# Local attention with keys and values kept in SBUF, and weighted values summed by VectorE and TensorE

## The diff under test

Keys and values no longer go through DRAM. Tile i now holds token position i in its lower 64 partitions and position i + 34 in its upper 64, so that the six keys of a step are six neighbouring tiles; ScalarE copies the projected keys and values of a tile from PSUM into a ring of ten slots in SBUF. Where six slots wrap round the end of the ring, a VectorE operation over them is issued in two pieces. The two positions at the seam between the halves come from an extra halo tile, which is normalised and projected once more, and from two copies held back to the last step. The embedding runs one tile per step in place of two in the first steps, in the order of EMB, and its output is copied to SBUF by half tiles. All loops of this part are unrolled.

The values are multiplied with the key outermost and the 16 channels of a head innermost (before: the key innermost). In place of VectorE's reduction over six keys, VectorE adds the products of keys 3 to 5 to those of keys 0 to 2, and TensorE sums the three that are left while it transposes: per 128 columns it does three matmuls against the identity that accumulate in PSUM, where there was one transpose. VectorE does the values of step j - 1 in step j, and the residual adds of step j - 2; the weights have two buffers.

```diff
+EMB = (0, 17, 16, 1, 18) + tuple(range(2, 16))
+HALO = 2
+SLOTS = 10
+LAST = NT - 1
+
+
+def turn_of(i):
+
+    return i if i < HALO else i + 1
+
+
+def tile_of(a):
+
+    return a if a < HALO else None if a == HALO else a - 1
...
+def pieces(j):
+
+    first = 2 * j % SLOTS
+    n = min(KV6, SLOTS - first)
+    return [(0, n, first)] + ([(n, KV6, 0)] if n < KV6 else [])
...
-        qkv = [carve(ab, 128, 3 * D) for s in range(2)]
+        kv = carve(ab, 128, SLOTS, 2 * D)
+        qs = [carve(ab, 128, 2, D) for s in range(2)]
+        later = carve(ab, 128, 2, 2 * D)
...
-        kvw = [carve(ab, 128, KV6, 2 * D) for s in range(2)]
-        qw = [carve(ab, 128, 2, D) for s in range(2)]
-        prod = carve(ab, 128, 2 * KV6 * D)
+        prod = carve(ab, 128, 2, KV6, D)
+        wval = carve(ab, 128, 2, KV6, D)
         sc = sb("sc", [128, 2, H, KV6])
         smax = sb("smax", [128, 2, 32])
         ew = sb("ew", [128, 2, 32, 4])
         esum = sb("esum", [128, 2, 32])
         erec = sb("erec", [128, 2, 32])
-        w6 = sb("w6", [128, 32, KV6])
-        ow = [carve(ab, 128, 2, D) for s in range(2)]
-        w_in = [sem(f"w_in{s}") for s in range(2)]
-        w_done, w_sub, w_exp, w_o = (sem(n) for n in ("w_done", "w_sub", "w_exp", "w_o"))
+        w6 = [sb(f"w6{s}", [128, 32, KV6]) for s in range(2)]
...
-            def load_w(j, s, last=False):
-
-                sp.wait_ge(a_st[0], 32 * (j + 2))
-                sp.wait_ge(a_st[1], 32 * (j + (1 if last else 2)))
-                apart(sp)
-                need(sp, w_done, j - 1)
-                apart(sp)
-                for h in range(2):
-                    sp.dma_start(kvw[s][h * B:(h + 1) * B], qkv_v[:, bass.ds(4 * j + 2 * h, KV6), D:3 * D])\
-                      .then_inc(w_in[s], 16)
...
+            def gather(i):
+
+                j, q = i // 2, i % 2
+                pe.wait_ge(w_av, j + 1)
+                pe.wait_ge(a_xnT, turn_of(min(2 * j + 7, LAST - 1)) + 1)
+                need(pe, l_oT, i - 1)
+                for c in range(KC):
+                    for k in range(KV6 // 2):
+                        last = pe.matmul(psT[q][:, c * 128:(c + 1) * 128], wval[:, q, k, c * 128:(c + 1) * 128], ident[:],
+                                         start=(k == 0), stop=(k == KV6 // 2 - 1))
+                last.then_inc(l_tr, 1)
+
+            def l_project(i):
+                j, q = i // 2, i % 2
+                pe.wait_ge(l_oT, i + 1)
+                pe.wait_ge(a_h0, min(j + 10, len(EMB)))
+                need(pe, l_h1, i - 1)
+                for c in range(KC):
+                    pe.matmul(psE[q], oT[q][:, c * 128:(c + 1) * 128], wout_sb[:, c, :], start=(c == 0), stop=False)
+                edge = 0 if j == 0 else 2 if j == WT - 1 else 1
+                pe.matmul(psE[q], cnt_sb[:, edge, :], bout_sb[:], start=False, stop=True).then_inc(l_mm, 1)
...
+            for j in range(WT + 2):
+                if j == 2:
                     pe.wait_ge(s_const, 16 * len(CONSTS))
-                if not (isinstance(j, int) and j < 1):
-
-                    pe.wait_ge(a_h0, min(2 * j + 8, ET) if isinstance(j, int) else (2 * j + 8 if patches else ET))
-                    l_part(j - 1, 1 - s)
-                for n in range(normed):
-                    turn(2 * j + 6 + n, n)
-                for n in range(normed):
-                    project(2 * j + 6 + n, n)
-                for n in range(patches):
-                    embed(2 * j + 8 + n, n)
-            steps(pe, step)
-            l_part(WT - 1, 0)
+                done = [2 * (j - 2), 2 * (j - 2) + 1] if j >= 2 else []
+                for i in done:
+                    gather(i)
+                for i in new_tiles(j, 4):
+                    turn(turn_of(i), j)
+                for i in new_tiles(j, 4):
+                    project(turn_of(i))
+                if j + 7 < len(EMB):
+                    embed(j + 7, j)
+                for i in done:
+                    l_project(i)
...
+            def qkv_out(a):
+                s, i = a % 2, tile_of(a)
+                ps = bank[4 + 2 * s]
+                act.wait_ge(a_mm, a + 1)
+                if i is None:
+                    act.copy(kv[B:2 * B, 0, :], ps[0:B, :])
+                    act.copy(kv[B:2 * B, 1, :], ps[B:2 * B, :]).then_inc(a_qkv, 1)
+                    return
+                need(act, w_qk, i // 2 - 1)
+                act.copy(qs[i // 2 % 2][:, i % 2, :], bank[5 + 2 * s][:, 0:D])
+                if i < 2:
+                    act.copy(later[0:B, i, :], ps[B:2 * B, :])
+                need(act, w_av, (i - 8) // 2 + 1 if i >= SLOTS else 0)
+                act.copy(kv[:, (i + 2) % SLOTS, :], ps[:, :]).then_inc(a_qkv, 1)
...
+            cw = Chain(dve, w_ch, 4)
+            cv = Chain(dve, w_cv, 1)
+
+            def w_scores(j):
                 cw.tile(j)
-
-                dve.wait_ge(w_in[s], ((j - s) // 2 + 1) * 64 if isinstance(j, int) else (j - s) * 32 + 64)
-                kk = kvw[s][:, :, 0:D]
-                pv = prod.rearrange("p (q k n) -> p q k n", q=2, k=KV6)
-                cw(v.tensor_tensor(pv, qw[s].unsqueeze(2).to_broadcast([128, 2, KV6, D]),
-                                   kk.unsqueeze(1).to_broadcast([128, 2, KV6, D]), ALU.mult))
+                if j == 0:
+                    dve.wait_ge(s_ring, 1)
+                if j == WT - 1:
+                    dve.wait_ge(w_edge, 1)
+                dve.wait_ge(a_qkv, turn_of(min(2 * j + 3, LAST - 1)) + 1)
+                for lo, hi, first in pieces(j):
...
+                    last = v.tensor_tensor(prod[:, :, lo:hi, :], qs[j % 2].unsqueeze(2).to_broadcast(shape),
+                                           kv[:, first:first + hi - lo, 0:D].unsqueeze(1).to_broadcast(shape), ALU.mult)
+                last.then_inc(w_qk, 1)
+                dve.wait_ge(w_qk, j + 1)
                 cw(v.tensor_reduce(sc[:].rearrange("p q h k -> p q k h"),
-                                   prod.rearrange("p (q k h d) -> p q k h d", q=2, k=KV6, h=H), AX.X, ALU.add))
-
+                                   prod.rearrange("p q k (h d) -> p q k h d", h=H), AX.X, ALU.add))
+                need(dve, w_wt, j)
...
+            def w_values(j):
+                cv.tile(j)
                 dve.wait_ge(w_wt, j + 1)
-                need(dve, l_tr, 2 * j - 2)
+                need(dve, l_tr, 2 * j)
                 for q in range(2):
-                    pq = prod[:, q * KV6 * D:(q + 1) * KV6 * D].rearrange("p (h d k) -> p h d k", h=H, d=HD)
-                    vv = kvw[s][:, :, D:2 * D].rearrange("p k (h d) -> p h d k", h=H)
-                    wv_ = w6[:, q * H:(q + 1) * H, :].unsqueeze(2).to_broadcast([128, H, HD, KV6])
-                    last = v.tensor_tensor(pq, vv, wv_, ALU.mult)
-                cw(last)
-                v.tensor_reduce(ow[s][:].rearrange("p q n -> p (q n)"),
-                                prod.rearrange("p (n k) -> p n k", k=KV6), AX.X, ALU.add).then_inc(w_o, 1)
-                dve.wait_ge(w_o, j + 1)
-                dve.sem_inc(w_done, 1)
-            def step(j, s, normed, patches):
-                def l_adds():
-                    if not (isinstance(j, int) and j < 1):
-                        l_add(2 * j - 2, 0)
-                        l_add(2 * j - 1, 1)
-
-                def stats():
-                    if isinstance(j, int) and j == 6:
-                        dve.wait_ge(a_txt, 32)
-                    for n in range(normed):
-                        i = 2 * j + 6 + n
-                        a_stats(i, n, i < ET if isinstance(j, int) else patches > 0)
-
-                w_tile(j, s, l_adds, stats)
-            steps(dve, step)
-            l_add(2 * WT - 2, 0)
-            l_add(2 * WT - 1, 1)
-
-            cl.tile(NT - 1)
-            l_stats(NT - 1, 0)
+                    for lo, hi, first in pieces(j):
+                        weight = w6[j % 2][:, q * H:(q + 1) * H, lo:hi].rearrange("p h k -> p k h").unsqueeze(3)
+                        last = v.tensor_tensor(wval[:, q, lo:hi, :].rearrange("p k (h d) -> p k h d", h=H),
+                                               kv[:, first:first + hi - lo, D:2 * D]
+                                               .rearrange("p k (h d) -> p k h d", h=H),
+                                               weight.to_broadcast([128, hi - lo, H, HD]), ALU.mult)
+                cv(last)
+                v.tensor_tensor(wval[:, :, 0:3, :], wval[:, :, 0:3, :], wval[:, :, 3:6, :], ALU.add).then_inc(w_av, 1)
+
+            for a in range(7):
+                a_stats(a)
+            dve.wait_ge(s_const, 16 * len(CONSTS))
+            for j in range(WT + 2):
+                if j < WT:
+                    w_scores(j)
+                for i in new_tiles(j, 6):
+                    a_stats(turn_of(i))
+                if j < WT:
+                    w_sums(j)
+                if 1 <= j <= WT:
+                    w_values(j - 1)
+                if j == 2:
```

(163 more changed lines are left out.)

312 lines of the change are left out of this document (116 added, 196 removed).

## What the kernel has to compute

```
W = (L - 4) // 2 + 1                                  # L = 69 tokens, 64 batch rows
idx = arange(W)[:, None] * 2 + arange(4)[None, :]
q, k, v = split(x[:, idx] @ w_qkv, 3)                 # 16 heads of 16 channels
dots = einsum('bwqhd,bwkhd->bwhqk', q, k) * C ** -0.5
o = einsum('bwhqk,bwkhd->bwqhd', softmax(dots), v) @ w_out + b_out
out = zeros_like(x).at[:, idx.reshape(-1)].add(o)     # overlapping windows add up
h = h + out                                           # x above is layernorm(h)
```

## Where the time went without the edit

| what | value |
|---|---|
| time, median of three runs | 1632.44 us (1631.14 to 1633.38) |
| time of the profiled execution | 1634.56 us, span 1632.8 us |
| granted TensorE clock, mean | 0.892 |
| busy: PE, DVE, ACT, POOL | 1380.4, 1251.8, 905.8, 453.9 us |
| attention steps: first and last multiply of scores start | 60.2 and 426.9 us |
| loads of q, k, v from DRAM | 34, of 768 KB, 8.9 us to landing |
| stores of q, k, v to DRAM | 70, of 192 KB, 2.7 us to landing |

### Its profile

The page is one execution under the profiler, slowest core; times in us unless marked ns, Lnnn a source line. Parts: engine busy times, 40 slices in busy tenths (PEclk is TensorE's granted clock), DMA queues, the critical chain, the costliest instruction groups (busy, mean ns, idle before and its releaser), DMA issues.

```text
span 1632.8 us, 31537 instructions
## 1 busy us (share of the span) xinstructions
PE 1380.4 (85%) x9638; PEld 1208.2 (74%) x9638; DVE 1251.8 (77%) x2563; ACT 905.8 (55%) x2498; POOL 453.9 (28%) x614
## 2 busy tenths in 40 slices
PE   6778776766369999996850999999999999999997
PEld 4455443333259888885740999999999999999997
DVE  0478999999858887884754788888888888888885
ACT  1223233232136666663531778778787787877875
POOL 1125544455410000000575122222222222222222
PEclk9898876666569999997975899999999999999998
DMA  4477865556311111112546577677776777867763
GB/s 157 116 190 193 206 147 117 124 124 134 93 31 37 35 32 34 33 30 67 171 152 235 164 226 234 202 236 214 216 244 200 233 220 204 258 199 226 228 203 90
DMA packets 170880, 255.21 MB, mean 156 GB/s; under 512 B 26350, under 2 KB 122748, under 8 KB 170620
## 3 DMA queue, kind: packets, MB, share of 16 engines
q1 hardware_dynamic: 156300, 234.24, 47.5%
q0 software_dynamic: 14448, 19.35, 6.9%
HBM read 201.40 MB, written 52.14 MB: 155 GB/s over the span
## 4 chain that ended last, share of the span: by engine, by line
PE 55%; DVE 19%; DMA 7%; POOL 6%; issue 6%; SPq 5%; ACT 1%; POOLq 0%; DVEq 0%; ACTq 0%
PE bank L989 28%; PE bank L1017 13%; DVE mem L1547 4%; POOL xs_d L1436 3%; DVE mem L1549 3%; DVE mem L1526 3%; DVE sc L1528 3%; PE bank L677 2%; SPq L541 2%; DMA erow<-in_emb 2%; PE bank L799 2%; DMA a_d<-mem 2%; PE bank L819 1%; PE bank L778 1%; SPq L534 1%
## 5 line engine op out<-in xcount | busy, mean ns | idle before, releaser
L989 PE MATMUL bank<-xmh,w12h 128*128 128x256 f32 (+1 forms) x1344 | 379.2, 282 | 1.4 <-DVE xml L1887 1.4
L989 PE MATMUL bank<-xmh,w12l 128*128 128x256 f32 (+1 forms) x1344 | 379.5, 282 | 0.0
L989 PE MATMUL bank<-xml,w12h 128*128 128x256 f32 (+1 forms) x1344 | 379.4, 282 | 0.0
L989 PEld LDWEIGHTS bank<-xmh,w12h 128*128 128x128 f32 x1344 | 259.1, 193 | 1.8 <-DVE xml L1887 1.8
L989 PEld LDWEIGHTS bank<-xml,w12h 128*128 128x128 f32 x1344 | 259.1, 193 | 0.0
L989 PEld LDWEIGHTS bank<-xmh,w12l 128*128 128x128 f32 x1344 | 259.0, 193 | 0.0
L1461 POOL DMA_INDIRECT out_rows<-mem,idm x77 | 123.9, 1609 | 441.8 <-ACT mem L1316 393.5
L1283 ACT ACTIVATE mem<-bank,mem 128x256 f32<-128x256 f32 (+1 forms) x336 | 153.2, 456 | 158.8 <-issue 105.6
L1887 DVE TENSOR_TENSOR w12l<-w,w12h 128x512 fp32r<-128x512 f32 x336 | 218.3, 693 | 29.4 <-ACT w12h L1303 29.4
L1911 DVE SCALAR_TENSOR_TENSOR mem<-bank,mem 128x256 f32<-128x256 f32 (+1 forms) x336 | 154.2, 459 | 109.6 <-ACT mem L1283 109.6
L1303 ACT CAST w12h<-w 128x512 fp32r<-128x512 f32 x336 | 191.8, 624 | 35.2 <-DMA w<-in_w 35.2
(11 more groups left out here) (206 smaller groups left out, 2830.9 us busy)
## 6 DMA issues: line engine op xcount, KB each, us to landing
w<-in_w SPq DMA_DIRECT2D x84, 1024.0 KB, 6.9
w3s<-in_w SPq DMA_DIRECT2D x42, 1024.0 KB, 6.3
mem<-qkv_d SPq DMA_DIRECT2D x34, 768.0 KB, 8.9
qkv_d<-mem SPq DMA_DIRECT2D x70, 192.0 KB, 2.7
mem<-xs_d SPq DMA_DIRECT2D x35, 258.0 KB, 3.1
mem<-in_xp SPq DMA_DIRECT2D x19, 384.0 KB
mem<-in_b SPq DMA_DIRECT2D x42, 128.0 KB, 5.9
us_d<-mem SPq DMA_DIRECT2D x35, 128.0 KB, 2.4
```

The lines of the kernel that those rows point to most:

```text
L989: last = pe.matmul(ps, w[c], x[c], start=(q == 0), stop=(q == len(parts) - 1))
```

## Measured

Run time went down by 4.0%.

The changed kernel takes 1568.53 us (median of 4 runs, 1566.43 to 1569.69) beside 1632.79 us (1631.14 to 1633.38). The ratio is 0.9601, with a 95% interval of 0.9583 to 0.9619: 64 us less. The profiled execution has a span of 1566.0 us, 66.8 us less than before, at a mean granted clock of 0.93.

What follows compares the result with a forecast made beforehand. VectorE was taken to bound the attention steps, with TensorE close behind after the change. Sixteen periods saving 4.2 us each give 67 us, with 3 us back at the start: 1632.4 - 67 + 3, about 1568 us, range 1548 to 1594 us.

Steps and rivals of the forecast that it cites:

- 16 steps of 18.7 us: Attention steps: VectorE and TensorE so close that each waits at times; 18.7 us a step, saving 4.2 us over 16 periods, 67 us.
- 3 us given back at the start: Start of the attention: a seventh tile of statistics ahead of the scores and constants sent later cost 3 us.
- VectorE bounds the steps before: Attention steps of the kernel before: bound by VectorE, busy 55.01 of 60 us between 150 and 210 us.
- VectorE's 21.0 us a step: VectorE's work per attention step before the change, from 55.01 of 60 us busy and steps of 22.9 us on average.
- The value multiplies fall to 1.68 us and the add costs 1.68 us: VectorE, each step: two multiplies from 2.81 to 1.68 us each, 2.3 us less; reduction of 3.35 us becomes add, 1.7 less.
- the 18.1 us forecast: VectorE's step after: 17.1 us of work, about 18.1 us with gaps between instructions and pieces at the ring's end.
- The waits for loads and for weights go, since keys stay in SBUF and the values come a step later: VectorE's waits in the attention: 14.8 us for loads of q, k, v and 6.9 us for GpSimd's weights go away.
- TensorE becomes a second bound and costs some waiting: Attention steps after: TensorE needs 17.9 us early, 18.4 us late, close to VectorE's 18.1; mutual waits make 18.7 us a step.
- forecast 17.9: TensorE per early step: 18.5 us busy, plus 2.5 for eight more matmuls, less 3.1 for one embedding fewer.
- 18.4 us was forecast: TensorE per late step: 15.9 us busy at a clock of 0.61, plus 2.5 us for eight more matmuls.
- not 2.5: TensorE's sum, each step: eight more matmuls against the identity at 319 ns add 2.5 us.

## Afterwards

### Why the prediction was right, and where it was not

The forecast was 1568 us, from 16 steps of 18.7 us in place of 22.9 and 3 us given back at the start. Measured were 1568.53 us and steps of 18.78 us in place of 22.92. The size of VectorE's saving and the second bound on TensorE were seen rightly; that the mean step was met to 0.1 us is in part luck, as the bullets below show.

The main cause of the measured outcome: VectorE has 3.6 us less to do in each of the 17 attention steps, and the changed kernel orders its queues so that this shows, the norms of a step's result a step later above all. In the kernel before neither of the two is enough alone. The new value path put alone into the kernel before took 1635.25 us beside 1635.73 us on the same chip (ratio 0.9996). The norms and their stores put one step later, alone, took 1633.65 us (0.9999). Both together, with keys and values still stored and loaded back, took 1585.65 us (0.9704), 47 of the 64 us. The changed kernel with its old value path took 1597.07 us (0.9767): there the new value path is worth 27 us and all the rest of the change 38. What the later norms are worth within the changed kernel is not shown; no run put them back alone.

- **VectorE bounds the steps before.** Right. It was busy 55.01 of 60 us, and the old value path put back into the changed kernel lengthened the step from 18.78 to 20.34 us. VectorE's 21.0 us a step was mis-sized: it laid the mean step of 22.9 us over a stretch in which a step lasts 22.17 us, which makes 20.3 us.
- **The value multiplies fall to 1.68 us and the add costs 1.68 us.** Nearly right: 1.78 us both, 3.6 us less a step where 3.9 were forecast. VectorE's own pace came to 17.1 us, or 17.8 where the value multiplies come in pieces, and not to the 18.1 us forecast.
- **The waits for loads and for weights go, since keys stay in SBUF and the values come a step later.** They went, 14.8 and 6.9 us. But the step took these waits for all that DRAM and the order cost, and so the value path's gain as safe by itself. This is the step that failed. In the kernel before, statistics, GpSimd's scales, ScalarE's norm, the copies behind it, TensorE's transposes and the exponential form a ring through in-order queues. With the new value path it takes 20.5 us, and 23.0 where TensorE's sum falls on the low clock. In the kernel before, where TensorE's transposes take 0.8 us in place of a sum of 2.95 or 5.49, it is by estimate about 18 us (20.5 - 2.95 + 0.8, or 23.0 - 5.49 + 0.8), and VectorE's own 22.17 us a step hid it; VectorE taken down by 3.6 us runs into it, and into loads issued late behind the same norm's store. With the new value path alone, the waits for loads rose to 45.6 us, those for the exponential to 20.7 us. With loads that waited for no store, 37.5 us of waits for them stayed and the kernel took 12 us less than the kernel before; with the norms a step later as well it took 52 us less (1581.11 us). The changed kernel runs the norms one step after their residual adds (before: in the same step), which the prediction had in its diff and did not price.
- **The place of keys and values.** The round trip through DRAM itself costs 3 us in the kernel before (0.9979 when the loads wait for no store) and some 4 us once the ring is broken. The remaining 17 us between 1585.65 us and the changed kernel belong to all else that it does: values and adds a step later, one embedding a step, unrolled loops, no loads. The traces show where they lie: against the kernel with the new values and later norms alone, the changed kernel starts its first reduction of scores 5.1 us earlier and takes 74.9 us in place of 95.2 for the first four steps, where the other waits 10.8 us for one load. The other twelve steps take 225.7 us in place of 223.1, and the end gives some of it back. What in the first four steps brings the gain was not separated.
- **TensorE becomes a second bound and costs some waiting.** Right in kind: VectorE waits 33.8 us for it at the residual add. Right in size only where TensorE still embeds: over seven such steps it was busy 126.64 / 7 = 18.1 us a step, forecast 17.9, and a step took 19.7 us, 1.6 us above that. For the late steps 18.4 us was forecast, from durations at a granted clock of 0.61; measured were 27.41 / 2 = 13.7 us at 0.90, and a step there is VectorE's own 17.1 us. Two terms were mis-sized. The sum adds (75.9 - 13.9) / 17 = 3.6 us a step and not 2.5: the mean length of one transpose record was taken for the cost of one matmul. And one embedding a step in place of two makes the embedding last longer, its last matmuls at 281.2 us in place of 210.6, so the steps between got one where the forecast had none. Steps of 14.5 to 25.4 us have a mean of 18.8, near the 18.7 forecast for all of them; that these errors cancelled is luck.
- **3 us given back at the start.** Wrong in place. The first reduction of scores came 3.7 us earlier, at 59.9 us. The end gave back instead: the last reduction came 69.9 us earlier, the first load of the next stage only 65.2 us earlier (landing 465.5 and 400.3 us), as the values and sums of the last two steps now stand behind it.

### What to carry to other kernels

An engine that looks full can hide a ring that is nearly as long. Before a saving on it is priced, follow one item through all in-order queues once round and compare that time with the step; a norm or store that is not needed soon can stand a step later in its queue, which cost nothing here (0.9999 where it brought nothing). Test the parts of a change each alone and together: here two parts brought 0.0% each and 3.0% together. And forecast unlike steps apart: one mean step can be right while its stages are not.

### What was not expected of the hardware

**GpSimd stretched by VectorE's multiplies.** GpSimd's small operation on 128 x 2 elements, 0.73 us when alone, took 3.71 us in the kernel before with the new value path alone, where it started at 212.23 us, 0.26 us into a VectorE multiply that ended at 215.35 us; it ended 0.59 us after that. In that kernel 51 operations of GpSimd started within a long multiply or add of VectorE, and all took longer than usual; the 20 that started within a reduction kept their 0.2 to 0.7 us. The Trainium skill, page "SBUF — State Buffer", section "SBUF: two separate sides", says that VectorE and GpSimd share a pair of ports under an exclusive lock, which a VectorE instruction with two SBUF inputs takes against a GpSimd instruction that reads SBUF, and that the loser "fully blocks". These times agree. It is a large part of the ring: in that round two of the four operations on a tile's scale were stretched, 1.74 and 3.71 us, and on the other tile one of 2.63 us. Beside their usual 0.22, 0.73 and 0.27 us that is 6.9 of the 20.5 us, by estimate; no run took the stretching away.

**The key innermost costs VectorE more than half again.** The same 1536 products took 2.81 us with the key innermost (six reads of values 2 KB apart) and 1.76 to 1.78 us with the 16 channels of a head innermost, in either kernel. The order of the weights and of the products changed with it. The page "SBUF — State Buffer" of the Trainium skill, section "Door 1: The DMA port swizzle", describes lines of 16 bytes and a penalty for each access that crosses to a new one; the direction agrees, and no run here isolates it.

**Less work, lower clock.** With TensorE's sum cut down to transposes, 3.5 us a step less, its granted clock fell from 0.87 to 0.80 and its busy time by only 1.7 us a step. In two more kernels with the transposes in place of the sum the clock was 0.79 (VectorE adds all) and 0.82 (old value path), all over 150 to 330 us; in the kernel before it was 0.74. The levels between which these means lie are 1.2 and 2.4 GHz. The same sum of 24 records took 2.95 us in one place of a trace, at a clock of 1.00, and 5.49 us in another, at 0.50. Taking work off a TensorE that was 89% busy was worth half of what its durations said.
